# Chained scans of two batch rows, and a reordered opening, test product and end, in an integrate-and-fire kernel with a feed-forward layer

**Profiler page.** One profiled execution on the slowest core, in us unless ns is written; L12 is line 12 of the kernel. 1 busy time (PEld: TensorE's weight loads), 2 busy tenths in 40 slices (PEclk: granted clock), 3 DMA queues, 4 the chain that ended last, 5 costly groups with the idle time before them and its releaser, 6 DMA issues.

```text
span 145.9 us, 2739 instructions
## 1 busy us (share of the span) xinstructions
PE 118.3 (81%) x1038; PEld 100.5 (69%) x1038; DVE 117.3 (80%) x167; ACT 100.3 (69%) x133; POOL 32.7 (22%) x48
## 2 busy tenths in 40 slices
PE   0655699586999699969987998789969989999910
PEld 0444467475978687959766977787859778879800
DVE  0499988699999999999999999999999999310000
ACT  4447991799986998599869886997599852441110
POOL 7870000330303330403050304030302040004040
PEclk9999999999999999999999999999999999999995
DMA  3999910089999999996999689999781888102002
GB/s 98 328 405 420 420 67 0 0 157 185 189 326 210 194 314 313 234 320 229 163 175 354 211 180 270 364 360 182 130 251 64 145 147 261 60 4 23 6 0 29
DMA packets 10247, 28.40 MB, mean 195 GB/s; under 512 B 1064, under 2 KB 3954, under 8 KB 10226
## 3 DMA queue, kind: packets, MB, share of 16 engines
q0 software_dynamic: 3328, 9.21, 37.3%
q1 hardware_dynamic: 6832, 18.88, 34.3%
q10 hardware_dynamic: 66, 0.04, 0.1%
HBM read 10.52 MB, written 9.44 MB: 137 GB/s over the span
## 4 chain that ended last, share of the span: by engine, by line
DVE 46%; PE 37%; ACT 6%; DMA 4%; issue 2%; POOL 1%; SPq 1%; POOLq 0%; DVEq 0%
DVE sums L558 29%; PE ps_y L311 12%; PE ps_h L305 11%; DVE third L577 7%; DMA x_sb<-in_x_dram 4%; DVE spikes L597 4%; PE ps_x L242 4%; DVE pick L627 3%; PE ps_s L278 2%; PE ps_y L314 2%; ACT rates L413 2%; PE ps_m L254 2%; ACT spikes_t L438 1%; PE ps_m L293 1%; POOL out_dram L762 1%
## 5 line engine op out<-in xcount | busy, mean ns | idle before, releaser
L558 DVE TENSOR_TENSOR_SCAN sums<-rates,v_scan 128x512 f32<-128x512 f32 x64 | 79.4, 1266 | 1.6 <-ACT rates L413 1.6
L311 PE MATMUL ps_y<-w_sb,hid 128*128 128x256 f32 x144 | 37.7, 414 | 0.0
L413 ACT ACTIVATE rates<-ps_x 128x1024 f32<-128x1024 f32 x32 | 31.0, 1024 | 4.8 <-PE ps_x L242 4.8
L311 PEld LDWEIGHTS ps_y<-w_sb,hid 128*128 128x128 f32 x144 | 27.9, 204 | 6.9 <-issue 3.3
L305 PE MATMUL ps_h<-slot_in,w_sb 128*128 128x128 f32 x256 | 31.9, 278 | 0.1
L305 PEld LDWEIGHTS ps_h<-slot_in,w_sb 128*128 128x128 f32 x256 | 30.5, 192 | 1.5
L762 POOL DMA_INDIRECT out_dram<-rows_out,row x8 | 14.2, 1779 | 52.2 <-issue 27.9
L242 PE MATMUL ps_x<-ident,x_sb 128*128 128x128 f32 x128 | 20.6, 312 | 3.4 <-DMA x_sb<-in_x_dram 2.3
L794 POOL DMA_DIRECT2D x_sb<-resting x8 | 10.1, 1320 | 55.3 <-PE ps_x L242 37.5
L242 PEld LDWEIGHTS ps_x<-ident,x_sb 128*128 128x128 f32 x128 | 16.8, 161 | 5.4 <-DMA x_sb<-in_x_dram 3.1
L577 DVE TENSOR_TENSOR third<-sums,rates 128x1024 f32<-128x1024 f32 x16 | 19.3, 1204 | 0.0
(11 more groups left out here) (70 smaller groups left out, 71.8 us busy)
## 6 DMA issues: line engine op xcount, KB each, us to landing
x_sb<-resting POOLq DMA_DIRECT2D x8, 1024.0 KB, 10.3
out_dram<-x_sb SPq DMA_DIRECT2D x16, 512.0 KB, 8.2
x_sb<-in_x_dram SPq DMA_DIRECT2D x15, 512.0 KB, 9.1
w_sb<-in_L_ffn_W_dram SPq DMA_DIRECT2D x2, 1024.0 KB, 9.8
x_sb<-in_x_dram SPq DMA_DIRECT2D x2, 256.0 KB, 3.5
out_dram<-rows_out,row POOLq DMA_INDIRECT x8, 7.0
cond_sb<-in_cond_dram ACTq DMA_DIRECT2D x1, 32.0 KB, 1.8
b_sb<-in_L_ffn_b_dram ACTq DMA_DIRECT2D x1, 4.0 KB
```

What stands on the lines that cost most here:

```text
L311: return nc.tensor.matmul(ps_y[:], hid[:, i], w2_sb[:, i], start=False, stop=(i == IK - 1))
L413: nc.scalar.activation(rates[:, k % 2, half, q * PB:(q + 1) * PB].rearrange("p b (m t) c -> p (b m) t c", t=PTILES), ps_x[n % 2][:].rearra ...
L558: nc.vector.tensor_tensor_scan(out=sums[:, k % 2, half, b].rearrange("p s c -> p (s c)"), data0=r, data1=r, initial=v0_scan[:, half, bass. ...
```

**Starting point.**

| | us |
|---|---|
| median of 3 runs (lowest to highest) | 147.69 (146.91 to 148.50) |
| profiled execution, its own time | 147.58 |
| its span | 145.9 |
| PE busy | 118.3 (81%) |
| DVE busy | 117.3 (80%) |
| ACT busy | 100.3 (69%) |
| POOL busy | 32.7 (22%) |
| DVE `third`, 16 of | 1.20 each |
| DVE `spikes` (join_gates), 15 of | 0.68 each |
| DVE `pick`, 8 of | 0.69 each |

**Computes.**

```python
rates = relu(x) * 0.001
def step(voltage, rate_t):
    for _ in range(4):
        voltage = voltage + rate_t
        spikes = floor(voltage)
        voltage = voltage - spikes
    return (voltage, spikes)
_, spikes = scan(step, cond, swapaxes(rates, 0, 1))
s = swapaxes(spikes, 0, 1) / 0.001
out = x + relu(s @ W1 + b1) @ W2 + b2
```

**Patch.** Two batch rows of one feature half are now scanned by one instruction of 1028 elements. Between them stand four elements in `rates`: 2^60, -2^60, 0 and half of the second row's first value, which the scan's two additions turn into the second row's start. GpSimd writes the first three once, and ScalarE the fourth per group, in one more small copy. So a group has 4 scans instead of 8, and `make_third` of the first part moves ahead of `make_place`. On TensorE `weigh` moves from behind inner tile 1 to behind inner tile 5 (in iteration 6 from 5 to 7), and the register load of the number of further rounds moves ahead of `fill_slots`. In the opening the first half of the test product comes ahead of the turns of group 1, and `weigh` of group 0 and the second turn come inside and behind the second half. For the last group the spikes are counted and turned by part, the two bias products are left out, b1 is added by ScalarE in eight Relus of 128 columns, and b2 less the resting output is added by VectorE as it copies the result.

```diff
+LINK = 2
+CHAIN = PB * (S + LINK) * 2 - LINK * 2
+FLUSH = 2.0 ** 60
...
-        rates = sb("rates", [P, 2, HK, GB, S, 2])
-        sums = sb("sums", [P, 2, HK, GB, S, 2])
+        rates = sb("rates", [P, 2, PARTS, HK, PB, S + LINK, 2])
+        sums = sb("sums", [P, 2, PARTS, HK, PB, S + LINK, 2])
...
+            def count_tiles(k, tiles):
+                for t in tiles:
                     for half in range(HK):
                         mm = nc.tensor.matmul(ps_cnt[:, t:t + 1], token_tile(k, half, t), ones[:, 0:1],
                                               start=(half == 0), stop=(half == HK - 1))
-                mm.then_inc(counted, 1)
+                return mm
+
+            def count_by_part(g, k, it):
+
+                pe.wait_ge(spikes_sure, g + 1)
+                pe.wait_ge(b1_kept, 1)
+                for q in range(PARTS):
+                    pe.wait_ge(spikes_made, g * PARTS + q + 1)
+                    mm = count_tiles(k, range(q * PTILES, (q + 1) * PTILES))
+                    if q == PARTS - 1:
+                        mm.then_inc(counted, 1)
+                    turn_spikes(g, k, it, q)
...
+            def inner_alone(i):
+                for half in range(HK):
+                    mm = nc.tensor.matmul(ps_h[i // HALF_I][:, i % HALF_I], w1_sb[:, half, i * P:(i + 1) * P],
+                                          slot_in[:, half * SLOTS:(half + 1) * SLOTS], start=(half == 0), stop=(half == HK - 1))
+                return mm
+
+            def outer(i, first=False):
+                return nc.tensor.matmul(ps_y[:], hid[:, i], w2_sb[:, i], start=first, stop=(i == IK - 1))
...
+            def load_more(g):
+                pe.wait_ge(place_step, g * 3 + 3)
+                return nc.tensor.value_load(extra[0:1, g % 2:g % 2 + 1], min_val=0, max_val=TILES)
...
             turn(0, 0, 0, [1])
+            pe.wait_ge(consts_made, CONSTS)
             pe.wait_ge(b1_step, 7)
             pe.wait_ge(block_step, 4)
             for n in range(2):
                 nc.tensor.matmul(ps_h[n][:].rearrange("p i s -> p (i s)"), b1_parts[:],
                                  block_of[:, n * HALF_I:(n + 1) * HALF_I].rearrange("p i s -> p (i s)"),
                                  start=True, stop=True).then_inc(rest_pre_ready, 1)
-            turn(1, 1, 0)
-            weigh(0, 0, 0)
-
             pe.wait_ge(w2_loaded, 16)
-            pe.wait_ge(rest_hid_ready, 2)
             pe.wait_ge(small_loaded, 16 * 2)
             pe.wait_ge(bias_cleared, 1)
             nc.tensor.matmul(ps_y[:], ones32[0:2], bias_rows[:], start=True, stop=False)
-            for i in range(IK):
+            pe.wait_ge(rest_hid_ready, 1)
+            for i in range(HALF_I):
+                outer(i)
+            turn(1, 1, 0, [0])
+            pe.wait_ge(rest_hid_ready, 2)
+            for i in range(HALF_I, IK):
                 mm = outer(i)
+                if i == IK - 2:
+                    weigh(0, 0, 0)
             mm.then_inc(y_ready, 1)
+            turn(1, 1, 0, [1])
             count(0, 0, 0)
             turn_spikes(0, 0, 0, 0)
             turn_spikes(0, 0, 0, 1)
             rank(0, 0, 0)
 
+            pe.wait_ge(place_step, 3)
+            more = nc.tensor.value_load(extra[0:1, 0:1], min_val=0, max_val=TILES)
             fill_slots(0, 0, 0)
             turn(2, 2, 0, [0])
             pe.wait_ge(w1_loaded, 16)
             for g in range(GROUPS):
                 it, k = divmod(g, RING)
-                pe.wait_ge(place_step, g * 3 + 3)
-                further_rounds(g, nc.tensor.value_load(extra[0:1, k % 2:k % 2 + 1], min_val=0, max_val=TILES))
+                further_rounds(g, more)
+                if g == GROUPS - 1:
+                    pe.wait_ge(slot_in_ready, g + 1)
+                    for i in range(IK):
+                        mm = inner_alone(i)
+                        if i % HALF_I == HALF_I - 1:
+                            mm.then_inc(pre_ready, 1)
+                    pe.wait_ge(y_used, g + 1)
+                    for i in range(IK):
+                        pe.wait_ge(hid_ready, g * 2 + i + 1)
+                        mm = outer(i, first=(i == 0))
+                    mm.then_inc(y_ready, 1)
+                    break
                 for n in range(2):
                     inner_bias(n)
                 pe.wait_ge(slot_in_ready, g + 1)
@@ -376,54 +434,64 @@
                     mm = inner(i, slot_in)
                     if i % HALF_I == HALF_I - 1:
                         mm.then_inc(pre_ready, 1)
-                    if i == (5 if g == GROUPS - 2 else 1):
+                    if i == (IK - 1 if g == GROUPS - 2 else 5):
                         ahead(g, 1, weigh)
                 ahead(g, 2, lambda g, k, it: turn(g, k, it, [1]))
                 pe.wait_ge(y_used, g + 1)
-                early = 2 if g == GROUPS - 2 else 0
-                if early:
+                if g == GROUPS - 2:
                     outer_bias()
-                for i in range(early):
-                    pe.wait_ge(hid_ready, g * 2 + i // HALF_I + 1)
-                    outer(i)
+                    pe.wait_ge(row_ready, g + 1)
+                    nc.tensor.transpose(ps_b1, b1_sb[:], ident[0:IK, 0:IK]).then_inc(b1_turned, 1)
+                    for i in range(IK):
+                        if i == 3:
+                            ahead(g, 1, count_by_part)
+                            ahead(g, 1, rank)
+                        if i == 5:
+                            more = load_more(g + 1)
+                            ahead(g, 1, fill_slots)
+                        pe.wait_ge(hid_ready, g * 2 + i // HALF_I + 1)
+                        mm = outer(i)
+                    mm.then_inc(y_ready, 1)
+                    continue
                 ahead(g, 1, count)
                 ahead(g, 1, lambda g, k, it: turn_spikes(g, k, it, 0))
                 ahead(g, 1, lambda g, k, it: turn_spikes(g, k, it, 1))
-                if not early:
-                    outer_bias()
-                for i in range(early, IK):
-                    if i == early + 1:
+                outer_bias()
+                for i in range(IK):
+                    if i == 1:
                         ahead(g, 1, rank)
-                    if early and i == 5:
-                        ahead(g, 1, fill_slots)
                     pe.wait_ge(hid_ready, g * 2 + i // HALF_I + 1)
                     mm = outer(i)
                 mm.then_inc(y_ready, 1)
-                if not early:
-                    ahead(g, 1, fill_slots)
+                more = load_more(g + 1)
+                ahead(g, 1, fill_slots)
                 ahead(g, 3, lambda g, k, it: turn(g, k, it, [0]))
...
             def make_rates(g, k, it, parts=range(PARTS)):
+                if 0 in parts:
+                    act.wait_ge(v0_halved, 1)
+                    nc.scalar.copy(rates[:, k % 2, :, :, 0, S + LINK - 1, 1],
+                                   v0_half[:, :, g, :, 1].rearrange("p k q -> p q k")).then_inc(link_ready, 1)
                 for q in parts:
                     for half in range(HK):
                         n = q * HK + half
                         act.wait_ge(x_turned, g * CHUNKS + n + 1)
                         nc.scalar.activation(
-                            rates[:, k % 2, half, q * PB:(q + 1) * PB].rearrange("p b (m t) c -> p (b m) t c", t=PTILES),
-                            ps_x[n % 2][:].rearrange("p (t m) -> p m t", t=PTILES).unsqueeze(3).to_broadcast([P, P, PTILES, 2]),
+                            rates[:, k % 2, q, half, :, 0:S].rearrange("p b (m t) c -> p b m t c", t=PTILES),
+                            ps_x[n % 2][:].rearrange("p (t b m) -> p b m t", t=PTILES, b=PB).unsqueeze(4).to_broadcast(
+                                [P, PB, S // PTILES, PTILES, 2]),
                             ACT.Relu, scale=DT).then_inc(rates_ready, 1)
...
             make_rates(0, 0, 0, [0])
-            make_rates(0, 0, 0, [1])
             act.wait_ge(block_step, 3)
             nc.scalar.copy(block_of[:], block_col[:].unsqueeze(2).to_broadcast([PARTS_K, IK, SLOTS])).then_inc(block_step, 1)
+            make_rates(0, 0, 0, [1])
             for n in range(2):
                 act.wait_ge(rest_pre_ready, n + 1)
                 relu(n).then_inc(rest_hid_ready, 1)
@@ -495,7 +563,6 @@
             open_full(0, 0, 0, 0)
             make_rates(1, 1, 0, [0])
             open_room(0, 0, 0, 0)
...
-            make_rates(1, 1, 0, [1])
...
             nc.scalar.activation(bias_rows[0:1], ps_y[0:1], ACT.Copy, scale=-1.0).then_inc(y_used, 1)
+            make_rates(1, 1, 0, [1])
...
+                if g == GROUPS - 1:
+                    for i in range(IK):
+                        if i % HALF_I == 0:
+                            act.wait_ge(pre_ready, g * 2 + i // HALF_I + 1)
+                        if i == 0:
+                            act.wait_ge(b1_kept, 1)
+                        nc.scalar.activation(hid[:, i], ps_h[i // HALF_I][:, i % HALF_I], ACT.Relu,
```

(125 more changed lines are left out.)

11 lines of the change are left out of this document (5 added, 6 removed).

**After the run.** The kernel now needs 14.8% more time.

| | before | after |
|---|---|---|
| median us (lowest to highest) | 147.3 (146.57 to 148.5), 4 runs | 169.36 (168.5 to 169.89), 4 runs |
| profiled execution, span us | 145.9 | 166.9 |
| PE busy us (share) | 118.3 (81%) | 128.5 (77%) |
| DVE busy us (share) | 117.3 (80%) | 115.0 (69%) |
| mean granted TensorE clock | 0.985 | 0.896 |

The ratio after to before is 1.148 (95% interval 1.138 to 1.158). Ratios are taken over the runs within 1.5% of their kernel's fastest and medians over all runs; the kernels with weigh moved back scatter by up to 5% from run to run, the slower runs mostly with a lower mean clock of TensorE, so their range stands beside the median.

A forecast was written before the change was run, and what follows sets the result against it. The prediction took VectorE's loop through the later weigh as the bound, a 15.4 us period: 147.7 + 4.5 (five periods) - 1.0 (end) - 0.5 (opening) = 150.7 us; it predicted 150.5 us, range 146 to 152.8 us.

The forecast's parts named there:

- the cost that it did name, of weigh: Main loop: weigh behind the sixth inner tile makes VectorE's tell wait; both end about 9.2 us after place, not 7.5 us.
- The failed step: Main loop, place to tell: VectorE alone would arrive about 7.5 us after place, with only weigh to wait for.
- the forecast's 15.4 us: Main loop: period from place to place with weigh later, 0.9 us more than before, over five periods +4.5 us.
- its old period of 14.4 us: Middle of the run before the change: period from place to place, VectorE setting the pace and idle about 0.1 us.
- The opening: Start of the kernel: test product starts earlier, but VectorE's tell waits for it; taken as -0.5 us.
- A chained scan: VectorE: one scan of 1028 elements takes about 2.38 us, against about 2.45 us for two in a row.
- VectorE's own period: Main loop: VectorE's own work, with 0.4 us saved per group, would allow a period of about 14.0 us.
- The end: End of the kernel: dropping two bias products, 0.43 and 0.62 us, gives back about 1.0 us; split Relu hides behind products.

**Why the prediction was wrong.**

The prediction said slower, about 150.5 us (146 to 152.8 us); measured were 169.36 us, against 147.3 us before. Its direction held, but in the main by luck: the main cause was another one than it named, and the cost that it did name, of weigh, was the smaller part.

**The main cause is the join of the first part's gates (VectorE puts ScalarE's two gates, `full` and `room`, together into spikes), for which VectorE now asks 3.3 us after place, while ScalarE makes its second input, room, only behind two copies that wait for TensorE's outer products and gather.** VectorE waited 24.0 us for room in the changed kernel, 0.8 us before. With room alone moved ahead of those copies the changed kernel took 156.6 us, 12.8 us less. With that join alone moved forward in the kernel before, and nothing else changed, that kernel took 169.9 us.

**The failed step: from place to tell, the prediction let VectorE arrive by its own instructions, about 7.5 us after place, and took only weigh as something that VectorE waits for.** In the five periods of the main loop VectorE reached tell 9.4 to 12.2 us after place, and never because of weigh: it had waited 1.96 to 4.75 us for room. With room moved ahead it was ready for tell 7.5 us after place, so its own time was right and the wait was left out. `third` went ahead of place, and of three single scans one went, as half of a chain, behind the join; so place to join shrank from 5.6 us to 3.3 us. In the kernel before, room was done 5.4 us after place (74.92 plus 1.14, less 70.65) and the join began at 5.6 us, a slack of 0.2 us. This stood in the timeline that the prediction was read from. It asked for each moved instruction how long it takes, and for weigh what it releases, but not for the join what it needs. An idle time of nothing ahead of the join in the main loop was read as no wait, and was a wait just avoided.

**The wait closes a loop.** Room, the first join, a chained scan, tell, a scan, the second join, a scan, the marks of the active tokens, their rank on TensorE, the 14 outer products behind it, the gather, the copy of the slots, room: each waits for the one ahead of it. VectorE stands still for room and TensorE for the second join (1.96 us) and for weigh's input (0.72 us), so a period takes 16.0 us at full clock instead of 14.6 us.

**The clock was not in the sum at all.** In the kernel before, the granted clock was 1.00 from the first place to the seventh. In the changed kernel TensorE stands still for 2 us ahead of count and 0.7 us ahead of weigh, and its granted clock falls to its lower level, 1.2 GHz, for parts of four of the five periods (mean 0.87 to 0.89); the first of the five has the same gaps and stayed at 1.00. At the lower level 14 outer products took 4.56 us instead of 3.27 us, on the very path that VectorE waits for. With 16 useless transposes per period in the larger gap the clock stayed at 1.00 from the second place on and the kernel took 160.2 us, 9 us less. The Trainium skill, "TensorE: Matmul & The Clock Gate", section "What's actually happening", says that the lower clock is the default and that activity lifts it; by that rule, the runs agree.

**Weigh was mis-sized.** The prediction had weigh and tell end 9.2 us after place, 1.7 us too late for VectorE, in every period. With the room wait out of the way, weigh began 7.6 us after place and VectorE waited 0.35 to 0.40 us in three periods, and 2.52 and 1.82 us in two others; in the first of these TensorE had stood still for 1.55 us between inner tiles, and in the second its outer products had run at a lower clock. The five periods then took 15.2 us on average, near the forecast's 15.4 us, but by chance: by three of 14.4 to 14.5 us and two of 16.6 and 15.9 us. TensorE was nearer to place than before mainly for two reasons: with `third` ahead of place, place comes 0.9 us after the outer products resume and not 0.4 us, and the gap of 0.57 us behind the register load ahead of the bias products is gone. Moving weigh back as well gave another 5.4 us by the medians (151.2 us). In the changed kernel itself the wait for room hides all of the wait for weigh but 2.6 us in the opening. The sum also took its old period of 14.4 us from the shortest of the five; they took 14.6 us on average.

**The opening was forecast at -0.5 us and cost 7.2 us up to the second place.** Nearly all of it lies between first and second place: 20.2 us instead of 13.3 us. There VectorE waits 3.3 us for the room of group 1 and 2.6 us for weigh. TensorE is held back by the register load, now ahead of the gather (2.6 us after place, 1.3 us before), by a gap of 2.02 us between two inner tiles, and by a clock at a mean of 0.71 in that stretch. With room ahead of the copy there as well, weigh back, and the register load behind the gather again, the stretch took 14.7 us.

**What held.** A chained scan was put at 2.38 us and took 2.345 us; VectorE's own period was put at 14.0 us, and undisturbed periods took 13.95 us with the two waits out of the way. With all the moves back together (room ahead of the copies in the main loop and the opening, weigh early, the register load behind the gather) the kernel took 147.9 us (143.9 to 151.6) beside 146.2 us of the kernel before on that chip; its profiled run, one of the fastest, took 70.3 us from the second to the seventh place, 2.8 us less than before. The end was put at -1.0 us: the stretch from the seventh place on took 0.7 us less in the changed kernel and 1.2 us less (30.1 us against 31.3 us) with room moved ahead.

What stays open: the gaps of 1.5 to 2.9 us in which TensorE stands still between two inner tiles while nothing in the trace holds it. In the changed kernel there is one, in the opening; with room moved ahead, with or without weigh's move, one lay in the main loop too. The fastest profiled run has none above 0.8 us, and whether they make the scatter of the others is not shown. Why the clock fell in four periods and not in the first is open too.

**What to carry to other kernels.**

When instructions are merged or moved on an engine, list for every instruction behind them when its inputs are ready on the other engines, and compare that with when it is now wanted; a wait that was zero because two times happened to match is the first to break. A producer behind an unrelated copy in another engine's program order is late by that copy's wait, however early its own inputs are, so the repair can be to move the producer and not the consumer, as it was here. If two busy engines start to take turns, count TensorE's lower clock on top of the wait: here it doubled the loss in the main loop.

**What the runs showed of the hardware.**

- Work that nothing reads made a kernel faster: 96 more FP32 transposes of a constant, in time in which TensorE stood still, brought 169.4 us down to 160.2 us: the granted clock was 1.00 in the five periods instead of 0.87 to 0.89 in four of them.
- The scan costs 2.09 ns per element beyond 512 (2345 less 1266 ns, over 516), so joining two scans saves little: with 1.27 us for 512 elements, two less one of 1028 is 0.19 us of busy time, and by the clock of the timeline about 0.1 us, as two in a row take 2.44 us. The Trainium skill, "DVE: opcode table, instruction layouts, handler registers and perf-mode slots", section "Datapath and trigger behaviour", states that the built-in scan runs at half throughput. The trace agrees roughly: `third`, an addition of 1024 FP32 elements, takes 1215 ns in the same kernel, 1.19 ns per element with its fixed part, and the scan 2.09 ns, 1.8 times as much.
- A register load on TensorE ahead of the gather held the gather up: 1.6 us passed between VectorE's write of the number and the gather in the opening of the changed kernel (29.55 to 31.12 us). With the load behind the gather, the gather began 0.15 us after `pick`.
